# Full matmul shapes and small work moved to GpSimd in a one-core audio tower

**Profiler page.** The page is one execution under the profiler, slowest core; times in us unless marked ns, Lnnn a source line. Parts: engine busy times, 40 slices in busy tenths (PEclk is TensorE's granted clock), DMA queues, the critical chain, the costliest instruction groups (busy, mean ns, idle before and its releaser), DMA issues.

```text
span 892.0 us, 20593 instructions
## 1 busy us (share of the span) xinstructions
PE 845.5 (95%) x6356; PEld 672.7 (75%) x6356; DVE 699.9 (78%) x2679; ACT 549.8 (62%) x1316; POOL 306.9 (34%) x662
## 2 busy tenths in 40 slices
PE   5488999999999999999999999999999999999985
PEld 3366788778888788778888887788888877887763
DVE  1277888888888888888888888888888888888551
ACT  4435466666667666666676676666666666665653
POOL 2123333333344433333344333333443333333321
PEclk9998999999999999999999999999999999999996
DMA  3200000000000000000000000000000000000000
GB/s 104 58 6 6 1 2 15 14 16 14 13 13 10 5 11 13 13 13 13 13 13 3 10 13 13 13 13 13 13 9 4 13 13 13 9 10 10 10 9 18
DMA packets 19306, 12.86 MB, mean 14 GB/s; under 512 B 9224, under 2 KB 18816, under 8 KB 19274
## 3 DMA queue, kind: packets, MB, share of 16 engines
q1 hardware_dynamic: 19274, 12.47, 5.3%
HBM read 6.32 MB, written 6.14 MB: 14 GB/s over the span
## 4 chain that ended last, share of the span: by engine, by line
PE 85%; DVE 7%; DMA 3%; ACT 2%; issue 1%; SPq 1%; DVEq 0%; POOL 0%; ACTq 0%; POOLq 0%
PE bank_x L743 23%; PE bank_c L750 8%; PE bank_d L750 5%; PE bank_d L905 5%; PE bank_d L743 5%; DMA expert_f<-in_expert_w 3%; PE bank_e L834 3%; PE bank_b L852 3%; PE bank_b L971 3%; PE bank_c L743 2%; PE bank_b L894 2%; PE bank_e L743 2%; PE bank_e L835 2%; PE bank_e L839 2%; PE bank_d L979 2%; PE bank_a L845 2%
## 5 line engine op out<-in xcount | busy, mean ns | idle before, releaser
L743 PE MATMUL bank_x<-expert_h,y_s 128*125 128x384 f16 x1024 | 213.8, 331 | 2.1 <-DVE h L1074 1.9
L414 POOL TENSOR_SCALAR var_eps<-moments 125x2 f32<-125x2 f32 x128 | 30.0, 234 | 418.0 <-DVE moments L1050 298.9
L743 PEld LDWEIGHTS bank_x<-expert_h,y_s 128*125 128x125 f16 x1024 | 133.4, 138 | 27.2 <-DVE h L1074 3.7
L1069 DVE SCALAR_TENSOR_TENSOR h<-bank_x,mix_w,h 125x192 f32<-125x192 f32 x256 | 96.8, 410 | 3.1 <-PE bank_x L743 1.6
L418 POOL TENSOR_TENSOR rdev<-var_eps,minus_half 125x2 f32<-125x2 f32 x128 | 91.0, 711 | 10.6
L1074 DVE SCALAR_TENSOR_TENSOR h<-bank_x,mix_w,h 125x192 f32<-125x192 f32 x256 | 94.0, 409 | 0.0
L1043 DVE BATCH_NORM_STATS2 stats<-h 125x6 f32<-125x192 f32 x256 | 79.4, 352 | 8.2 <-ACT h L617 4.1
L743 PE MATMUL bank_x<-expert_h,y_g 97*125 97x384 f16 x256 | 84.9, 332 | 0.0
L750 PE MATMUL bank_c<-y_s,w_h 128*128 128x250 f16 x512 | 75.8, 278 | 3.8 <-ACT units_h L651 2.0
L617 ACT ACTIVATE h<-bank_a 125x384 f32<-125x384 f32 x32 | 15.7, 490 | 89.9 <-PE bank_a L927 89.9
L750 PEld LDWEIGHTS bank_c<-y_s,w_h 128*128 128x128 f16 x512 | 50.9, 104 | 13.4 <-ACT units_h L651 3.1
(11 more groups left out here) (218 smaller groups left out, 2300.4 us busy)
## 6 DMA issues: line engine op xcount, KB each, us to landing
out<-out_sb SPq DMA_DIRECT2D x32, 187.5 KB
frame_sb<-in_x SPq DMA_DIRECT2D x32, 97.7 KB
expert_f<-in_expert_w SPq DMA_DIRECT2D x1, 768.0 KB
expert_f<-in_expert_w SPq DMA_DIRECT2D x1, 582.0 KB
w_sb<-in_w SPq DMA_DIRECT2D x1, 384.0 KB
w_f<-in_w SPq DMA_DIRECT2D x1, 256.0 KB
w_f<-in_w SPq DMA_DIRECT2D x1, 210.0 KB
wv_f<-in_wv SPq DMA_DIRECT2D x1, 192.0 KB, 28.5
```

The costliest lines, as they stand in the source:

```text
L743: last = pe.matmul(out_ap, a_, w_, start=(n == 0), stop=(n == len(five) - 1))
L1069: dve.scalar_tensor_tensor(h2[xp][:, t, :], bank_x[t][0:T, 0:C], mix_w[xp][:, t, 2 * pair:2 * pair + 1], so_far[:, t, :], ALU.mult, ALU.ad ...
```

**Starting point.**

| what | value |
|---|---|
| time, median of 3 runs | 896.03 us (894.99 to 899.91) |
| profiled execution, time | 893.79 us |
| profiled execution, span | 892.0 us |
| TensorE matmuls | busy 845.5 us (95%), 6356 |
| TensorE weight loads | busy 672.7 us (75%), 6356 |
| VectorE | busy 699.9 us (78%), 2679 |
| ScalarE | busy 549.8 us (62%), 1316 |
| GpSimd | busy 306.9 us (34%), 662 |
| granted clock over 40 slices | 9 (tenths) or more in all but the last, which shows 6 |
| chain that ended last | TensorE 85%, VectorE 7%, DMA 3% |

**Task.**

```python
power = fft.real ** 2 + fft.imag ** 2
mel_energies = jnp.einsum('bnf,mf->bnm', power, mel_filters)
log_energies = jnp.log(mel_energies + 1e-06)
mfcc = jnp.einsum('bnm,km->bnk', log_energies, dct)
h = mfcc @ w_proj + b_proj
...
h = h + _L0_attn_ref(_layernorm(h), proj_w, proj_b)       # 64 queries over the other tokens, then a projection
h = h + _L0_ffn_ref(_layernorm(h), ...)                   # 8 experts, softmax, top 2, all experts computed
h = h + _L1_attn_ref(_layernorm(h), Wk, Wq, Wv)           # normed over a whole clip, 250 x 250 scores
h = h + _L1_ffn_ref(_layernorm(h), ...)                   # encoder and switch, top-1 expert of 8, gelu
...
w = top_probs / (jnp.sum(top_probs, axis=-1, keepdims=True) + 1e-09)
route_prob_max = jnp.max(route_prob, axis=-1)
out = out * route_prob_max[:, None]
```

**Modification.** Passes that used part of the array's rows or columns get the full shape, with zeros in the added weight rows. The small work of the log energies (the subtraction that makes the low part), of the top-2 weights and of the sums of the route exponentials is done on GpSimd. ScalarE's exponentials for two halves become one, for which VectorE subtracts the maximum; VectorE sums the top-8 exponentials in a reduction of its own.

```diff
-        mel_sb = sb("mel_sb", [2 * BINS, MEL])
+        mel_sb = sb("mel_sb", [2 * BINS, 128])
...
-        b2_h = sb("b2_h", [KB2, C], F16)
+        b2_h = sb("b2_h", [HOT_ROWS, C], F16)
...
-        mix_b = sb("mix_b", [128, 2, QUERIES])
+        mix_b = sb("mix_b", [128, 3, QUERIES])
...
-        hot_t = sb("hot_t", [KB2, TOKENS], F16)
+        hot_t = sb("hot_t", [HOT_ROWS, TOKENS], F16)
...
+            pool.memset(mel_sb[:, MEL:128], 0.0)
+            pool.memset(wv_h[0:KB, 3, :], 0.0)
+            pool.memset(qk_h[0:KB, 3, :], 0.0)
...
 # GpSimd, in a step: after the sum h1, before the layernorm of L
+                if l is not None:
+
+                    if b is not None:
+                        pool.wait_ge(po_h1, b + 1)
+                    pool.wait_ge(ac_log, l + 1)
+                    if old(l, 1):
+                        pool.wait_ge(pe_embed, l)
+                    pool.tensor_tensor(log_s[LOW_MEL:KE, :], log_mel[:, :], log_s[0:MEL, :],
+                                       ALU.subtract).then_inc(po_log, 1)
+                    pool.wait_ge(po_log, l + 1)
+                if c is not None:
+
+                    pool.wait_ge(ve_weigh, c + 1)
+                    pool.tensor_tensor(pick_w[:, :, :], top_exp[:, :, 0:2],
+                                       rdenom[:, :].unsqueeze(2).to_broadcast([T, 2, 2]),
+                                       ALU.mult).then_inc(po_own, 1)
...
+                    pool.tensor_tensor(pick_mix[:, :, :, :], pick_hot[:, :, :, :],
...
+                    pool.tensor_tensor(mix_w[cp][:, :, :], pick_mix[:, :, 0, :], pick_mix[:, :, 1, :],
+                                       ALU.add).then_inc(po_mix_w, 1)
...
 # GpSimd, at the end of a step
+                if e is not None:
+
+                    pool.wait_ge(ac_route_exp, e + 1)
+                    pool.tensor_tensor(route_four[:, :, :], route_exp[:, :, 0:4], route_exp[:, :, 4:8],
+                                       ALU.add).then_inc(po_own, 1)
...
+                    pool.tensor_tensor(route_two[:, :, :], route_four[:, :, 0:2], route_four[:, :, 2:4],
+                                       ALU.add).then_inc(po_own, 1)
...
+                    pool.tensor_tensor(route_sum[:, :], route_two[:, :, 0], route_two[:, :, 1],
+                                       ALU.add).then_inc(po_own, 1)
...
+                    pool.tensor_scalar(route_scaled[:, :], route_sum[:, :], OUT_SCALE, None,
+                                       ALU.mult).then_inc(po_route, 1)
...
 # ScalarE (the same is done for route_exp and best_rel)
-                    for t in range(2):
-                        act.activation(top_exp[:, t, :], top[:, t, :], ACT.Exp, bias=neg_top[:, t:t + 1],
-                                       scale=1.0 / EXPERT_SCALE, accum_out=exp_sum[:, t:t + 1]).then_inc(ac_top_exp, 1)
+                    act.activation(top_exp[:, :, :], top_rel[:, :, :], ACT.Exp,
+                                   scale=1.0 / EXPERT_SCALE).then_inc(ac_top_exp, 1)
...
 # TensorE
-                    last_act, kg = act_s[KB:128, 1, toks], slice(KB, 128)
+                    last_act, kg = mixed, slice(0, 128)
...
-                    pe.matmul(bank_a[0:MEL, 0:TOKENS], mel_sb[:, :], power[:, :],
+                    pe.matmul(bank_a[:, 0:TOKENS], mel_sb[:, :], power[:, :],
...
-                                (qk_tl[KB:128, 1, half(t)], xn_s[KB:128, 1, :])]
+                                (qk_tl[:, 1, half(t)], xn_s[:, 1, :])]
...
-                    pe.wait_ge(ve_log, l + 1)
+                    pe.wait_ge(po_log, l + 1)
...
-                        last = pe.matmul(halves(bank_a, T, C)[:, t, :], log_s[0:MEL + 1, half(t)],
-                                         embed_h[0:MEL + 1, 1, :], start=False, stop=True)
+                        last = pe.matmul(halves(bank_a, T, C)[:, t, :], log_s[:, half(t)],
+                                         embed_h[:, 1, :], start=False, stop=True)
...
-                        last = pe.matmul(bank_b[0:QUERIES, 0:C], mix_b[0:rows_, n_, :], attn_sb[0:rows_, n_, :],
+                        last = pe.matmul(bank_b[:, 0:C], mix_b[0:rows_, n_:n_ + 2, :], attn_sb[0:rows_, n_, :],
...
 # VectorE
-                    dve.wait_ge(ac_route_exp, 2 * o + 2)
-                    dve.tensor_scalar(route_scaled[:, :], route_sum[:, :], OUT_SCALE, None,
-                                      ALU.mult).then_inc(ve_own, 1)
-                    dve.wait_ge(ve_own, own + 1)
+                    dve.wait_ge(po_route, o + 1)
                     dve.reciprocal(route_prob[:, :], route_scaled[:, :]).then_inc(ve_own, 1)
...
+                    dve.tensor_reduce(exp_sum[:, :], top_exp[:, :, :], AX_X, ALU.add).then_inc(ve_own, 1)
...
-                    for t in range(2):
-                        last = dve.tensor_reduce(neg_max[:, t:t + 1], bank_d[0:T, t * TOKENS:(t + 1) * TOKENS],
-                                                 AX_X, ALU.max, negate=True)
-                    last.then_inc(ve_max_d, 1)
+                    dve.tensor_reduce(neg_max[:, :], halves(bank_d, T, TOKENS), AX_X, ALU.max,
+                                      negate=True).then_inc(ve_max_d, 1)
```

More of the change, by code:

```diff
@@ L73 @@
 KB2 = 32 + 8
+HOT_ROWS = 96
 EXPERT_SCALE = 64.0
@@ L173, in tower @@
         top_at = sb("top_at", [T, 2, 8], U32)
-        neg_top = sb("neg_top", [T, 2])
+        top_rel = sb("top_rel", [T, 2, 8])
         top_exp = sb("top_exp", [T, 2, 8])
@@ L214, in tower @@
         best_at = sb("best_at", [T, 2, 8], U32)
-        neg_best = sb("neg_best", [T, 2])
+        best_rel = sb("best_rel", [T, 2, 8])
+        route_four = sb("route_four", [T, 2, 4])
+        route_two = sb("route_two", [T, 2, 2])
         route_exp = sb("route_exp", [T, 2, 8])
@@ L267, in tower @@
             sem(n) for n in ("ac_h0", "ac_y0", "ac_y3g", "ac_route_exp", "ac_mask", "ac_hot_t", "ac_gelu"))
[L269 to L272, removed]
+        ve_mix_b, ve_h1, ve_y1, ve_top, ve_pick, ve_weigh, ve_pair, ve_combined = (
+            sem(n) for n in ("ve_mix_b", "ve_h1", "ve_y1", "ve_top", "ve_pick", "ve_weigh", "ve_pair", "ve_combined"))
+        ve_y1s, ve_y3s, ve_qk = (sem(n) for n in ("ve_y1s", "ve_y3s", "ve_qk"))
         ve_clip_var, ve_xnt, ve_values, ve_max_d, ve_probs_t = (
@@ L281, in tower @@
         po_rdev = [sem(f"po_rdev{k}") for k in range(4)]
-        po_h1, po_h3, po_token_sq, po_clip_rdev, po_units, po_own = (
-            sem(n) for n in ("po_h1", "po_h3", "po_token_sq", "po_clip_rdev", "po_units", "po_own"))
+        po_log, po_mix_w, po_route, po_h1, po_h3, po_token_sq, po_clip_rdev, po_units, po_own = (
+            sem(n) for n in ("po_log", "po_mix_w", "po_route", "po_h1", "po_h3", "po_token_sq", "po_clip_rdev", "po_units", "po_own"))
         block = ctx.enter_context(nc.Block())
@@ L332, in tower @@
         LOADS = {
-            "front": [(ident_sb[:, :], ident), (dft_sb[:, :], dft), (mel_sb[:, :], mel_w),
+            "front": [(ident_sb[:, :], ident), (dft_sb[:, :], dft), (mel_sb[:, 0:MEL], mel_w),
                       (dct_sb[:, :], dct_w), (embed_in[:, :], embed_w)],
@@ L406, in _ @@
                 pool.memset(g[:, :], 0.0)
-            pool.memset(neg_top[:, :], 0.0).then_inc(s_ones, 1)
+            pool.memset(top_rel[:, :, :], 0.0).then_inc(s_ones, 1)
             pool.wait_ge(s_ones, 1)
@@ L435, in step @@
             def step(j, par, clip):
-                l, b, x_, n, d, e = (clip(s) for s in "LBXNDE")
-                bp, dp = ((par + STAGES[s]) % 2 for s in "BD")
+                l, b, c, x_, n, d, e = (clip(s) for s in "LBCXNDE")
+                bp, cp, dp = ((par + STAGES[s]) % 2 for s in "BCD")
                 own = pool_own_before(j)
@@ L455, in step @@
                                        ALU.add).then_inc(po_h1, 1)
+                if l is not None:
[12 more added lines that the diff above has]
+                                       ALU.mult).then_inc(po_own, 1)
+                    pool.wait_ge(po_own, own + 1)
+                    pool.tensor_tensor(pick_mix[:, :, :, :], pick_hot[:, :, :, :],
+                                       pick_w[:, :, :].unsqueeze(3).to_broadcast([T, 2, 2, EXPERTS]),
+                                       ALU.mult).then_inc(po_own, 1)
+                    own = own + 2
+                    pool.wait_ge(po_own, own)
+                    pool.tensor_tensor(mix_w[cp][:, :, :], pick_mix[:, :, 0, :], pick_mix[:, :, 1, :],
+                                       ALU.add).then_inc(po_mix_w, 1)
                 if l is not None:
@@ L503, in step @@
                                        ALU.add).then_inc(po_token_sq, 1)
-            OWN = {"L": 2, "B": 1, "D": 1, "X": 4}
+                if e is not None:
+                    pool.wait_ge(ac_route_exp, e + 1)
+                    pool.tensor_tensor(route_four[:, :, :], route_exp[:, :, 0:4], route_exp[:, :, 4:8],
+                                       ALU.add).then_inc(po_own, 1)
+                    pool.wait_ge(po_own, own + 1)
```

(71 more changed lines are left out.)

**Effect.** Change in run time: -5.0%.

The changed kernel takes 851.41 us (850.69 to 853.5, 4 runs) against 895.77 us (894.99 to 899.91, 4 runs): ratio 0.9501, 95% interval 0.947 to 0.9533. That is faster, but by 5.0%, not by the 9% forecast, and it lies outside the range of 802 to 834 us. The profiled execution took 851.2 us, its span is 849.4 us.

What follows compares the result with a forecast made beforehand. The prediction took TensorE, busy all 50 us of the steady middle, to set the pace. Full shapes save 3.1 us a step, less 0.5 us for route sums: 2.6 us times 32 is 83 us, giving 814 us, range 802 to 834.

Steps and rivals of the forecast that it cites:

- the 9% forecast: Whole kernel: predicted 814 us, range 802 to 834; chance of faster 0.96, within 0.5% 0.02, slower 0.02.
- the price of a partial pass: TensorE's steady step: a 40-row pass among full ones costs about 0.25 us; removing all partial shapes saves 3.1 us a step.
- times 32: Whole kernel: 2.6 us left a step, multiplied by 32 pipeline steps, gives 83 us saved.
- the forecast 2.6 us each: Net gain of a step: 3.1 us off TensorE less 0.5 us lost to the route sums on GpSimd.
- VectorE's work still fits: Steady step: VectorE's 21.2 us become about 20.2 and still fit into 22.2 us.
- the work that VectorE loses: VectorE's step: loses log subtraction (0.5 us), three mix operations and one scaling (0.7 us), gains a small reduction (0.2 us).
- 0.5 us for the route sums: End of GpSimd's step: four dependent operations, about 0.9 us, delay VectorE and the next transposes; 0.5 us a step lost.
- the forecast 83 us: Total saving claimed for the kernel: 2.6 us a step times 32, leading to about 814 us.

**Why the prediction was right about the direction and wrong about the size.**

**The main cause of the outcome.** Bringing ten short passes of a step and the two 40 and 64 column products to the full shape took 3.16 us off TensorE's list in each full step (a step of 25.33 us without an idle gap became one of 22.17 us of work and 1.42 us of gaps). With the shapes alone the kernel took 830.7 us instead of 895.8; with the moved work alone, at the old shapes, 902.5 us. The moved work gave 20.7 us of the gain back, nearly all by one thing: the sums of the route exponentials were put last in GpSimd's in-order list. With these sums back on VectorE the kernel took 832.2 us; with the same four operations left on GpSimd, but ahead of the clip layernorm, 831.5 us; as changed, 851.4 us. What remains of the moved work costs 0.07 us a step (23.23 us against 23.16 with the shapes alone); no run parts the top-2 weights from the rest of it.

**Right: the price of a partial pass.** The forecast read from the starts of the matmuls that a pass of 40 to 64 rows among full ones costs 0.25 us more than a full one, and added up 3.1 us a step. It measured 3.16. The columns of a pass do not tell it: the 40-row pass has 192 of them, as the full ones around it have. The Trainium skill, TensorEngine Tiling (Array Packing), Key Properties, says that changing the tiling mode drains TensorE; the trace agrees as far as it goes: the pass with 40 rows starts 0.10 us late and the one behind it 0.14 us late, and passes of 97 or 105 rows among full ones start in time. That a short pass is such a change of mode, no run here shows.

**Wrong: "times 32".** The forecast multiplied what a step gains by 32, the number of clips. The trace has 26 full steps: a clip takes seven steps through the stages, so that the first six steps and those after the last clip's frames hold only some stages. From the start of the first full step to that of the last there are 25 lengths of a step. At the forecast 2.6 us each this makes 65 us, not 83. This was to be had from the starts of the frame transposes, and from the schedule in the code. It is 18 us of the miss; the first six steps gave 4.1 us that the forecast had not counted apart.

**Wrong: "VectorE's work still fits".** The forecast held that VectorE's 20.2 us of work would fit into a step of 22.2 us, and so took nothing off TensorE's 3.1 us for it. It compared sums of busy time, and the engines' lists are in order and tied to each other. With the shapes alone VectorE was busy 46.58 of 50 us, and TensorE was late by 0.95 us a step at three matmuls: the first of the switch, the first of the third expert pass and the transposes of the chosen experts. The step was 23.16 us where TensorE's work is 22.2. So of the 3.16 us only 2.18 come out. This part is 24 us of the miss (25 times 0.96, the forecast 2.6 less the measured 1.64 to 1.65 a step). That VectorE's results release the three is shown: the waits of their weight loads name them, with 8.8, 2.8 and 4.4 us in 17 steps. Leaving out one subtraction of 0.41 us on VectorE brought 0.16 us a step, and VectorE's wait for the router's result went up from 0.6 us in four times to 6.3 us in 17. So the step seems to be set by a loop through both lists, TensorE's up to the router's result and VectorE's from there on; that is argued from the waits.

**Half wrong: the work that VectorE loses.** The forecast had it fall from 21.2 us a step to 20.2. It was 21.5 (42.98 us in the 50.67 us of two steps; the forecast's own row, 42.35 us in 50, gives 21.4) and became 20.7 (41.45 us in the 47.41 us of two steps), though the log subtraction, put at 0.5 us, had taken 0.74 us on average before (23.7 us for 32). Some operations of VectorE that start while GpSimd is at a long one end only as that one ends: in the changed kernel `pick_hot` took 0.60 us from 439.80, and GpSimd's sum ended at 440.35; alone it takes 0.19 us. With the log subtraction alone moved to GpSimd, on top of the full shapes, the kernel took 832.8 us against 830.7, with a full step of 23.29 us against 23.16: no gain, and a mean of 594 ns for `pick_hot`. The Trainium skill, SBUF — State Buffer, Who interferes with whom, has the rule: a VectorE instruction with two SBUF inputs contends with a GpSimd instruction that reads SBUF, and the ports that both use are an exclusive lock. The trace agrees, at the ends of `top_rel` (439.47 against GpSimd's 439.43) and `pick_hot` (440.40 against 440.35).

**Right in the full steps: 0.5 us for the route sums.** VectorE's wait was forecast at about 0.8 us and measured at 1.28, and the loss in a step at 0.5 us. The step is 23.69 us with the sums at the end of GpSimd's list and 23.23 us with them on VectorE: 0.46 us. It is less than the wait because TensorE's other waits shrink when everything is later: they are 1.06 us a step with the sums on VectorE (23.23 less 22.17) and 0.6 us as changed (23.69 less 22.17, less 0.92 for the transposes into bank e, 15.7 us in 17 times).

**Missed: the end of the kernel.** With few clips left, the way from one engine to the next is what counts. The end after the last clip's frames takes 134.0 us as changed, 125.9 us with the route sums on VectorE, and 138.2 against 131.5 us at the old shapes. In it TensorE waits for the output to leave bank e 10.7 us in six times, against 5.2 us in five with the sums on VectorE. That is 5.5 of the 8.1 us between the two. For the other 2.6 us the granted clock offers itself: it is at 0.89 in one and at 0.71 in another stretch of 16 us, and falls from 1.00 (2.4 GHz) to 0.5 (1.2 GHz) at 770.0 and 793.9 us, right after TensorE's waits of 2.06 us (until 769.93) and 2.60 us (until 792.54). In the same steps the other kernel has 1.00 and falls later, from 810.7 us on; over the whole end the clock is 0.88 against 0.94 (windows of the changed kernel, then of the one with the sums on VectorE, from about the same step on):

```profile
763.00:779.00 16.00, 13.48 (x117) 12.04 (x116) 12.64 (x50) 6.93 (x17) 4.74 (x17) 0.89 0.05 13
779.00:795.00 16.00, 12.10 (x105) 10.38 (x102) 10.23 (x33) 8.03 (x14) 6.95 (x17) 0.97 0.04 10
795.00:811.00 16.00, 13.78 (x101) 11.77 (x102) 7.49 (x29) 8.93 (x18) 4.69 (x10) 0.71 0.02 6
```

```profile
752.00:768.00 16.00, 13.85 (x124) 12.23 (x123) 12.64 (x51) 7.72 (x18) 4.77 (x13) 1.00 0.05 13
768.00:784.00 16.00, 12.53 (x117) 10.70 (x115) 11.08 (x41) 10.28 (x23) 5.06 (x12) 1.00 0.05 14
784.00:800.00 16.00, 12.10 (x112) 9.96 (x112) 8.71 (x30) 10.13 (x23) 3.73 (x5) 1.00 0.05 13
```

That the lower clock follows from the waits is argued from their order in time, not shown by an experiment.

The parts of the miss add up: 18 us for the count of steps, 24 us for the step and 2.5 us for the end, less 4.1 us at the start, are 40 us, which is the forecast 83 us less the 42.6 us by which the two profiles differ.

**What to carry to other kernels.**

In a stream of full matmuls, read the distance between starts around every pass with few rows or columns, and fill the shape with zeros where that distance exceeds what a full pass with as many columns takes. Before a gain is multiplied, count the steps that really hold it. Check the next engine by its order and waits, not by its busy share. Work that is moved to an idle engine has to be placed where that engine is idle and its consumer isn't yet waiting: the same four operations cost 20 us at the end of a list and nothing a few operations earlier.

**What the hardware showed that was not expected.**

- A pass of 40 rows among full ones of 192 columns cost 0.32 us (a full one would have started at 433.65, the next pass came at 433.97), four times the 0.08 us of a full pass, by a delay of 0.10 us before it and 0.14 us behind it; passes of 97 and 105 rows cost nothing extra.
- A VectorE operation of 0.17 us on 125x2 numbers took 0.85 us with the shapes alone: it began 0.11 us after a GpSimd sum and ended, at 432.71, with it, at 432.68. So beside a GpSimd operation of 0.9 us even one of VectorE's smallest can cost as much as that.
- VectorE waiting 1.2 us a step for GpSimd cost nothing in the full steps at the old shapes (25.33 us with and without), and 0.46 us a step once TensorE was 3 us faster.
